# Lag products at the end of block 2, h transposed over blocks 3 and 4, the down product in block 4, and tables of parts and squares where ScalarE is idle

## The chip, the cores and the metric

The kernel runs on the 8 cores of one Trainium2 chip, each with one batch row of the input, the same program on each and no traffic between them. The time is the device time of the slowest core in microseconds. The engines are named as the profile names them: PE (TensorE, PEld its weight loads), DVE (VectorE), ACT (ScalarE), POOL (GpSimd), SP (SyncE). Each works through its own queue in order; an instruction that waits for a semaphore holds everything behind it on that engine.

## The reference, cut to what matters

```python
xn = layernorm(x)                                    # x: 8 x 512 x 128
k_real, v = xn @ Wk, xn @ Wv                         # 512 x 1024: 16 heads of 64
k = exp(1j * 10 * k_real); rotors = exp(1j * t * freqs)
out_pos   = real(cumsum(v * rotors) * conj(rotors)) / sqrt(t + 1)
out_assoc = real(cumsum(v * conj(shift(k, 1))) * k) / sqrt(t + 1)
s = (out_pos * gate0 + out_assoc * gate1) @ Wo       # 512 x 128
h = gelu(ternary(w_up) @ (xn / rms(xn)))             # 512 x 512
g = silu(ternary(w_down) @ (h / (rms(h) + 1e-8)))    # 512 x 128
return x + s * g
```

`ternary(w)` is the sign of w where |w| is over half the mean of |w|, and zero elsewhere.

## The kernel before, in words

The 1024 channels are cut into 8 blocks of 128 (c = 0 to 7). For each block PE makes the keys and the values (128 channels x 512 positions, three float32r products each: high times high, high times low, low times high), ACT turns the keys into sines and cosines (`key_trig`, `whole`), DVE binds them with the values and scans over time (`bind_even`, `bind_odd` L367, `scan_assoc`, `sum_odd` L378), POOL multiplies by the probe and adds (`probe_assoc` L264, `sum_probed` L270), and PE projects the result with Wo into `ps_out` (`project_summed` L712). That is the association path.

The position path works on sums of four positions ("parts"). A position index p is one block of channels in it, and the table `POSITION_AT` says in which block it is done: block 3 does p = 3 and 4, block 5 does p = 6 and 7, blocks 6 and 7 none. Its chain for each p is: `value_sums(p)` on PE, `outer_scaled(p)` on ACT (L554), `chunk_weights(p)`, `bind_pos`, `scan_pos` on DVE (L337 to L353), `turn_back(p)` (L252) and `y_sum(p)` (L258, L259) on POOL, and `project_parts(p)` on PE (L704), which also wants the weight table `part_weights(p)` that ACT makes (L561). `value_sums(p + 1)` writes the PSUM bank that `chunk_weights(p)` and `outer_scaled(p)` read, so it waits for them. After p = 7 ACT copies the projected parts out of PSUM (L666), PE spreads them over the output (`spread`, L766) and adds the last association products; DVE then gates, adds x, and two transfers store the result.

What lies a few positions back is handled apart: `lag_products` and `project_lags` (L734, nine products into `ps_out`).

The feed-forward path shares the queues. DVE finds the ternary weights in block 3 (`ternary` L392, after `sign` on ACT, L573). PE makes four tiles of h (`up`), ACT applies Gelu (`hidden`, which uses q, the inverse rms of xn), PE transposes the tiles (`h_back`, L752), ACT copies them to SBUF (`copy_h`, L586), and PE does `down` (L759, 16 products, 32 passes). For the rms of h, ACT squares each tile with a running sum (`squares`, L582) and divides (L657), POOL takes the root (L320), ACT adds epsilon (L664), DVE inverts, and ACT applies Silu to what `down` left.

The order of all of this is written out by hand in one loop over the blocks per engine. In the kernel before, PE has all four `h_back` at the end of block 4 and `project_lags` and `down` at the end of block 5; ACT has the tables of p = 3 and 4 in block 2, four `copy_h` and one `squares` in block 4, three `squares` and the mean (L657) in block 5, then the tables of p = 6 and 7; POOL takes the inverse of the input rms (L282) early and the root of the hidden mean square (L320) at the end of block 5, behind `y_sum(7)`.

Of the kernel before, what the change touches and what calls it, by code (L numbers as in the profile page):

```python
# [22 lines left out]
R = 4  # L23
# [65 lines left out]
def build(nc, x, params, w_k, w_v, w_v_t, w_o, w_up_t, w_down_t, out):  # L89
    ctx = ExitStack()  # L90
    with ctx:
# [142 lines left out]
        def _(pool):  # L234
# [37 lines left out]
            def input_rms():  # L272

                nc.gpsimd.tensor_tensor(sd, var, half, ALU.pow).then_inc(s_q, 1)
                pool.wait_ge(s_rstd, 1)
                pool.wait_ge(s_q, 1)
                nc.gpsimd.tensor_tensor(rms, sd, rstd, ALU.mult).then_inc(s_q, 1)
                pool.wait_ge(s_q, 2)
                nc.gpsimd.tensor_tensor(rms, rms, rms_eps, ALU.add).then_inc(s_q, 1)
                k_low(0)  # L280
                pool.wait_ge(s_q, 3)
                nc.gpsimd.tensor_tensor(q, rms, neg_one, ALU.pow).then_inc(s_q, 1)  # L282
# [17 lines left out]
            input_rms()  # L300
            k_low(1)
# [6 lines left out]
            for c in range(CB - 1):  # L308
                probe_assoc(c)
                sum_probed(c)  # L310
                for p in POSITION_AT[c]:
                    turn_back(p)
                    y_sum(p)
                if c == 0:
                    k_low(2)
                if c == 1:
                    v_low(2)
                if c == 5:
                    pool.wait_ge(s_hms, 1)
                    nc.gpsimd.tensor_tensor(h_rms[:, 1, :], h_rms[:, 0, :], half, ALU.pow).then_inc(s_hroot, 1)  # L320
# [189 lines left out]
        def _(act):  # L510
# [64 lines left out]
            def hidden(r):  # L575
                act.wait_ge(s_up, r + 1)
                nc.scalar.activation(h[:, r, :], ps_ff[r % 2], ACT.Gelu, scale=q[:, r:r + 1]).then_inc(s_gelu, 1)
# [40 lines left out]
            for c in range(CB):  # L618
# [15 lines left out]
                if c == 2:  # L634
                    part_weights(3)
                    part_weights(4)
                    rotor_abs(2)
                    rotor_trig(2)
                    sign(0)
                    sign(1)  # L640
                if c == 3:
                    hidden(0)
                    hidden(1)
                    outer_scaled(POSITION_AT[3][1])
                    hidden(2)
                    outer_scaled(POSITION_AT[4][0])
                    hidden(3)
                    nc.scalar.activation(warm[:, :], warm[:, :], ACT.Silu)
                if c == 4:
                    for r in range(R):  # L650
                        copy_h(r)
                    squares(0)
                if c == 5:
                    for r in range(1, R):
                        squares(r)
                    act.wait_ge(s_hss, R)
                    nc.scalar.mul(h_rms[:, 0, :], h_sum[:, :], 1.0 / FF).then_inc(s_hms, 1)  # L657
                if c + 1 < CB and c != 3 and POSITION_AT[c + 1]:
                    outer_scaled(POSITION_AT[c + 1][0])
                if c + 1 in (1, 2, 5, 6, 7):  # L660
                    part_weights(c + 1)
                if c == 6:
# [7 lines left out]
        def _(pe):  # L670
# [75 lines left out]
            def h_back(r):  # L746
                if r < 2:
                    pe.wait_ge(s_gelu, r + 3)
                else:
                    pe.wait_ge(s_hT, r - 1)  # L750
# [41 lines left out]
            for c in range(CB):  # L792
# [13 lines left out]
                if c == 3:  # L806
                    up(0)
                    up(1)
                if c:
                    for p in POSITION_AT[c - 1]:  # L810
                        project_parts(p)
                for p in POSITION_AT[c][1:]:
# [5 lines left out]
                if c == 0:  # L818
                    lag_products(1).then_inc(s_lag, 1)
                if c == 3:  # L820
                    up(3)
                if c == 4:
                    for r in range(R):
                        h_back(r)
                if c == 5:
                    project_lags()
# [35 lines left out]
```

## Time and profile before

| | us |
|---|---|
| median of 3 runs | 80.87 (80.05 to 80.87) |
| the profiled execution, whole | 80.65 |
| its span on the slowest core (7) | 78.9 |
| spans of the eight cores | 77.3 to 78.9 |

Busy on the slowest core: PE 62.6 us (79%), DVE 61.9 (78%), POOL 60.7 (77%), ACT 54.7 (69%). No engine is full and all four are near each other: the time is made by the waits between them. In slices of one fortieth of the span (1.97 us), in tenths:

```profile
PE   3999795599996867945999359998929999969800
DVE  2199677999999989896889999899366799992160
ACT  3306787299998599999999579605897996094000
POOL 6738986995999999999709988999895869990000
PEclk9999999999999999999579995699999999999998
```

Each digit is the busy share of a slice; PEclk is the clock granted to TensorE, in tenths of its full speed. On this core it falls to about half twice, near 37 to 41 us and near 47 to 51 us. The four rows of engines show no engine at 9 throughout. The difference of 1.75 us between the execution and its span is start and end outside the instructions, and is taken as fixed below.

### The profile page before, as it was taken

The numbers are of one execution on the slowest core, as the hardware profiler recorded it, in microseconds if no ns is written. First come the engines' busy times: TensorE is split into PE (matmuls) and PEld (weight loads), VectorE is DVE, ScalarE is ACT, GpSimd is POOL, SyncE is SP. The second block draws the span as 40 slices with busy tenths as digits, with TensorE's granted clock in tenths as the row PEclk, the third lists the DMA queues.
The fourth block names the chain that finished last, engine by engine and source line by source line (L and its number), as shares of the span: only waits on it lengthen the run. The fifth ranks groups of instructions, "written<-read, shape, count | busy, mean of one in ns | idle before, by whom it ended". The sixth has DMA issues, their size and how long they took to land.

```text
span 78.9 us, 1127 instructions; the slowest of 8 cores (77.3 to 78.9 us)
## 1 busy us (share of the span) xinstructions
PE 62.6 (79%) x303; PEld 47.1 (60%) x303; DVE 61.9 (78%) x139; ACT 54.7 (69%) x136; POOL 60.7 (77%) x69
## 2 busy tenths in 40 slices
PE   3999795599996867945999359998929999969800
PEld 1335572375653746914985227986918999769700
DVE  2199677999999989896889999899366799992160
ACT  3306787299998599999999579605897996094000
POOL 6738986995999999999709988999895869990000
PEclk9999999999999999999579995699999999999998
DMA  1368999400000000000000000000000000000004
GB/s 15 127 158 249 249 245 298 127 3 0 0 4 0 0 4 8 0 0 0 0 0 0 0 0 4 0 0 0 0 0 8 0 4 0 0 0 0 0 10 123
DMA packets 4166, 3.23 MB, mean 41 GB/s; under 512 B 320, under 2 KB 3392, under 8 KB 4160
## 3 DMA queue, kind: packets, MB, share of 16 engines
q1 hardware_dynamic: 4016, 3.15, 14.3%
q8 instruction: 2, 0.03, 0.2%
q14 instruction: 4, 0.03, 0.2%
q10 hardware_dynamic: 144, 0.02, 0.2%
HBM read 2.90 MB, written 0.26 MB: 40 GB/s over the span
## 4 chain that ended last, share of the span: by engine, by line
PE 39%; ACT 21%; DVE 20%; POOL 9%; issue 7%; DVEq 0%; ACTq 0%
PE psum L682 8%; PE psum L673 8%; PE psum L712 7%; ACT w_part L561 6%; PE psum L704 6%; PE psum L759 5%; POOL assoc L264 3%; DVE assoc L374 3%; PE psum L766 3%; DVE turn_r L327 2%; ACT turn_n L538 2%; DVE psum L367 2%; DVE assoc L378 2%; POOL assoc L270 2%; ACT trig L548 2%
## 5 line engine op out<-in xcount | busy, mean ns | idle before, releaser
L264 POOL TENSOR_TENSOR assoc<-assoc,trig 128x1024 f32<-128x1024 f32 x7 | 16.6, 2375 | 3.3 <-DVE assoc L378 3.3
L252 POOL TENSOR_TENSOR turned<-pos_s,rot 128x512 f32<-128x512 f32 x8 | 10.2, 1280 | 2.3 <-DVE pos_s L353 1.8
L712 PEld LDWEIGHTS psum<-wo,assoc 128*128 128x128 f32 x64 | 10.1, 227 | 0.7
L374 DVE TENSOR_TENSOR_SCAN assoc<-psum,assoc 128x255 f32<-128x255 f32 x16 | 10.1, 672 | 0.0
L561 ACT ACTIVATE w_part<-wo,coef 128x128 f32<-128x128 f32 x32 | 10.0, 400 | 0.0
L712 PE MATMUL psum<-wo,assoc 128*128 128x128 f32 x64 | 10.0, 310 | 0.0
L270 POOL TENSOR_TENSOR assoc<-assoc 128x512 f32<-128x512 f32 x7 | 9.3, 1333 | 0.6
L704 PE MATMUL psum<-w_part,y 128*128 128x256 f32 x32 | 8.0, 384 | 1.4 <-ACT w_part L561 1.4
L337 DVE SCALAR_TENSOR_TENSOR psum<-psum,rot,outer 128x128 f32<-128x128 f32 x16 | 4.9, 355 | 4.1 <-ACT outer L554 3.0
L682 PE MATMUL psum<-xnT_hi,wv_hi 128*128 128x512 f32 x8 | 4.2, 523 | 3.9 <-DVE psum L367 3.9
L673 PE MATMUL psum<-warm_pe 128*128 128x512 bf16 x16 | 6.2, 574 | 1.2 <-DVE warm_pe L427 1.2
L704 PEld LDWEIGHTS psum<-w_part,y 128*128 128x128 f32 x32 | 5.7, 190 | 2.2 <-issue 1.6
L538 ACT ACTIVATE turn_n<-psum 128x512 int32<-128x512 f32 x8 | 4.7, 590 | 3.2 <-PE psum L682 3.2
L367 DVE SCALAR_TENSOR_TENSOR psum<-psum,par,trig 128x512 f32<-128x512 f32 x8 | 6.0, 754 | 0.5
L359 DVE SCALAR_TENSOR_TENSOR assoc<-psum,par,trig 128x510 f32<-128x510 f32 x8 | 5.9, 741 | 0.5 <-ACT trig L548 0.5
L327 DVE SCALAR_TENSOR_TENSOR turn_r<-psum,turn_n 128x512 f32<-128x512 f32 x8 | 5.5, 682 | 1.1 <-ACT turn_n L538 1.1
L245 POOL TENSOR_TENSOR w_lag<-wo,coef 128x1536 f32<-128x1536 f32 x2 | 5.5, 2764 | 1.0 <-DVE coef L400 1.0
L554 ACT ACTIVATE outer<-psum,rot 128x128 f32<-128x128 f32 x16 | 5.0, 367 | 1.8 <-PE psum L682 1.8
L682 PE MATMUL psum<-xpd_hi,wv_hi 128*128 128x512 f32 x8 | 4.5, 562 | 1.6 <-DVE psum L337 1.2
L378 DVE TENSOR_TENSOR assoc<-psum,assoc 128x512 f32<-128x512 f32 x8 | 5.5, 690 | 0.2
L726 PE MATMUL psum<-w_lag,wvt 128*128 128x384 f32 x16 | 5.5, 485 | 0.0
L682 PE MATMUL psum<-xnT_hi,wk_hi 128*128 128x512 f32 x8 | 3.8, 480 | 1.9 <-DVE turn_r L327 1.4
(129 smaller groups left out, 165.4 us busy)
## 6 DMA issues: line engine op xcount, KB each, us to landing
wk_in<-w_k_dram SPq DMA_DIRECT2D x2, 256.0 KB, 5.9
wv_in<-w_v_dram SPq DMA_DIRECT2D x2, 256.0 KB, 4.9
wo<-w_o_dram SPq DMA_DIRECT2D x1, 512.0 KB, 6.8
wvt<-w_v_t_dram SPq DMA_DIRECT2D x1, 512.0 KB, 8.4
xt<-x_dram SPq DMA_DIRECT2D x1, 256.0 KB, 2.8
wu_in<-w_up_t_dram SPq DMA_DIRECT2D x1, 256.0 KB, 6.5
wd_in<-w_down_t_dram SPq DMA_DIRECT2D x1, 256.0 KB, 6.8
out_dram<-res SPq DMA_DIRECT2D x2, 128.0 KB, 2.2
```

The lines of the kernel that those rows point to most:

```text
L252: nc.gpsimd.tensor_tensor(turned[:, :, :, :], pos_s[:, c % 2, :, :].unsqueeze(2).broadcast_to((P, 2, 2, NL)), chunk_rotors(c).unsqueeze(1) ...
L264: nc.gpsimd.tensor_tensor(rows, rows, trig[:, c % NT, :, :], ALU.mult).then_inc(s_aprobe, 1)
L270: nc.gpsimd.tensor_tensor(rows[:, COS, :], rows[:, COS, :], rows[:, SIN, :], ALU.add).then_inc(s_asummed, 1)
L327: nc.vector.scalar_tensor_tensor(turn_r[:, c % 2, :], ps_k, TURNS, turn_n[:, c % 2, :], ALU.mult, ALU.subtract).then_inc(s_r, 1)
L367: nc.vector.scalar_tensor_tensor(ps_assoc, ps_v[:, L:T].unsqueeze(1).broadcast_to((P, 2, L)), gate_assoc[:, c:c + 1], trig[:, c % NT, :, 0 ...
L374: nc.vector.tensor_tensor_scan(row, ps_assoc[:, j, 0:L - 1], row, 0.0, ALU.add, ALU.add).then_inc(s_ascan, 1)
L378: nc.vector.tensor_tensor(assoc[:, c % NP, :, ODD, :], ps_assoc, assoc[:, c % NP, :, EVEN, :], ALU.add).then_inc(s_asum, 1)
L561: nc.scalar.mul(w_part[:, c, n, :], wo[:, c, :], coef[:, c, n:n + 1]).then_inc(s_wpart, 1)
L673: nc.tensor.matmul(ps_k, warm_pe[:, 0:P], warm_pe[:, :], start=True, stop=True)
L682: last = nc.tensor.matmul(out, w[w_part][:, c * P:(c + 1) * P], data[x_part][:, :], start=(n == 0), stop=(n == 2))
L704: last = nc.tensor.matmul(ps_parts[:, side * 2 * DM:(side + 1) * 2 * DM], y[:, c % NY, side, :], w_part[:, c, 2 * side:2 * side + 2, :].re ...
L712: last_product = nc.tensor.matmul(ps_out[:, 2 * a + e, :], rows[:, j, :].rearrange("p (l a) -> p a l", a=2)[:, a, :], wo[:, c, :], start=( ...
```

## The change

It moves instructions and changes three waits; no arithmetic changes.

- PE: `project_lags` from block 5 to the end of block 2. `h_back(0)` to the end of block 3; `h_back(1)` into block 4 ahead of `project_parts(3)`, `h_back(2)` and `h_back(3)` behind `project_parts(4)`; `down` from the end of block 5 to the end of block 4. `h_back(1)` no longer needs a copy of another tile; the later ones keep their wait for the copy two tiles back.
- ACT: the table of p = 4 from block 2 to block 3, between `hidden(2)` and `outer_scaled(5)`; `copy_h(0)` to block 3, ahead of the load of the Silu table; the table of p = 5 right behind the copies of block 4; `squares(0)` and `squares(1)` at the end of block 4; `squares(2)`, `squares(3)` and the mean stay in block 5.
- POOL: the inverse of the input rms from the start to the end of block 2, and the root of the hidden mean square from behind `y_sum(7)` to a place ahead of `turn_back(6)` in block 5.

```diff
@@ POOL
-                k_low(0)
-                pool.wait_ge(s_q, 3)
-                nc.gpsimd.tensor_tensor(q, rms, neg_one, ALU.pow).then_inc(s_q, 1)
...
             input_rms()
+            k_low(0)
             k_low(1)
...
                 probe_assoc(c)
                 sum_probed(c)
+                if c == 5:
+                    pool.wait_ge(s_hms, 1)
+                    nc.gpsimd.tensor_tensor(h_rms[:, 1, :], h_rms[:, 0, :], half, ALU.pow).then_inc(s_hroot, 1)
                 for p in POSITION_AT[c]:
                     turn_back(p)
                     y_sum(p)
...
-                if c == 5:
-                    pool.wait_ge(s_hms, 1)
-                    nc.gpsimd.tensor_tensor(h_rms[:, 1, :], h_rms[:, 0, :], half, ALU.pow).then_inc(s_hroot, 1)
+                if c == 2:
+                    pool.wait_ge(s_q, 3)
+                    nc.gpsimd.tensor_tensor(q, rms, neg_one, ALU.pow).then_inc(s_q, 1)
@@ ACT
             def hidden(r):
+                if r == 0:
+                    act.wait_ge(s_q, 4)
                 act.wait_ge(s_up, r + 1)
...
                     part_weights(3)
-                    part_weights(4)
                     rotor_abs(2)
...
                     hidden(2)
+                    part_weights(4)
                     outer_scaled(POSITION_AT[4][0])
                     hidden(3)
+                    copy_h(0)
                     nc.scalar.activation(warm[:, :], warm[:, :], ACT.Silu)
                 if c == 4:
-                    for r in range(R):
+                    for r in range(1, R):
                         copy_h(r)
-                    squares(0)
+                    part_weights(5)
                 if c == 5:
-                    for r in range(1, R):
+                    for r in range(2, R):
                         squares(r)
                     act.wait_ge(s_hss, R)
                     nc.scalar.mul(h_rms[:, 0, :], h_sum[:, :], 1.0 / FF).then_inc(s_hms, 1)
+                    part_weights(6)
                 if c + 1 < CB and c != 3 and POSITION_AT[c + 1]:
                     outer_scaled(POSITION_AT[c + 1][0])
-                if c + 1 in (1, 2, 5, 6, 7):
+                if c < 2:
                     part_weights(c + 1)
+                if c == 4:
+                    squares(0)
+                    squares(1)
+                if c == 5:
+                    part_weights(7)
@@ PE
             def h_back(r):
-                if r < 2:
-                    pe.wait_ge(s_gelu, r + 3)
-                else:
-                    pe.wait_ge(s_hT, r - 1)
+                pe.wait_ge(s_gelu, min(r + 3, R))
+                need(pe, s_hT, r - 1)
...
+                if c == 4:
+                    h_back(1)
                 if c:
                     for p in POSITION_AT[c - 1]:
                         project_parts(p)
+                if c == 4:
+                    h_back(2)
+                    h_back(3)
...
+                if c == 2:
+                    project_lags()
                 if c == 3:
                     up(3)
+                    h_back(0)
                 if c == 4:
-                    for r in range(R):
-                        h_back(r)
-                if c == 5:
-                    project_lags()
                     down()
```

How the queues read. First PE, from `project_summed(3)` in block 4 up to `value_sums(7)` in block 5 (a row is a line, an operation and its shape; `xN` counts equal instructions in a row). Before, with `down` (wd,hT) still further on:

```order
L712 MATMUL psum<-wo,assoc 128x128 x4
L704 MATMUL psum<-w_part,y 128x256 x4
L682 MATMUL psum<-xpd_hi,wv_hi 128x512
L682 MATMUL psum<-xpd_lo,wv_hi 128x512
L682 MATMUL psum<-xpd_hi,wv_lo 128x512
L752 MATMUL psum<-signed,h 128x128 x16
L682 MATMUL psum<-xnT_hi,wv_hi 128x512
L682 MATMUL psum<-xnT_lo,wv_hi 128x512
L682 MATMUL psum<-xnT_hi,wv_lo 128x512
L712 MATMUL psum<-wo,assoc 128x128 x4
L704 MATMUL psum<-w_part,y 128x256 x2
L682 MATMUL psum<-xpd_hi,wv_hi 128x512
```

Now, from the same `project_summed(3)`:

```order
L722 MATMUL psum<-wo,assoc 128x128 x4
L760 MATMUL psum<-signed,h 128x128 x4
L714 MATMUL psum<-w_part,y 128x256 x4
L760 MATMUL psum<-signed,h 128x128 x8
L692 MATMUL psum<-xpd_hi,wv_hi 128x512
L692 MATMUL psum<-xpd_lo,wv_hi 128x512
L692 MATMUL psum<-xpd_hi,wv_lo 128x512
L767 MATMUL psum<-wd,hT 128x128 x16
L692 MATMUL psum<-xnT_hi,wv_hi 128x512
L692 MATMUL psum<-xnT_lo,wv_hi 128x512
L692 MATMUL psum<-xnT_hi,wv_lo 128x512
L722 MATMUL psum<-wo,assoc 128x128 x4
```

Four of the 16 transposes have left the stretch for block 3, the other 12 stand around the parts, and `down` now stands ahead of `values(6)`, `project_summed(4)`, `project_parts(5)` and `value_sums(7)`.

Second POOL, in block 5, from `probe_assoc(5)` to `probe_assoc(6)`. Before:

```order
L264 TENSOR_TENSOR assoc<-assoc,trig 128x1024
L270 TENSOR_TENSOR assoc<-assoc 128x512
L252 TENSOR_TENSOR turned<-pos_s,rot 128x512
L258 TENSOR_TENSOR y<-turned 128x128
L259 TENSOR_TENSOR y<-turned 128x128
L252 TENSOR_TENSOR turned<-pos_s,rot 128x512
L258 TENSOR_TENSOR y<-turned 128x128
L259 TENSOR_TENSOR y<-turned 128x128
L320 TENSOR_TENSOR h_rms<-h_rms,small 128x4
L264 TENSOR_TENSOR assoc<-assoc,trig 128x1024
```

Now:

```order
L264 TENSOR_TENSOR assoc<-assoc,trig 128x1024
L270 TENSOR_TENSOR assoc<-assoc 128x512
L311 TENSOR_TENSOR h_rms<-h_rms,small 128x4
L252 TENSOR_TENSOR turned<-pos_s,rot 128x512
L258 TENSOR_TENSOR y<-turned 128x128
L259 TENSOR_TENSOR y<-turned 128x128
L252 TENSOR_TENSOR turned<-pos_s,rot 128x512
L258 TENSOR_TENSOR y<-turned 128x128
L259 TENSOR_TENSOR y<-turned 128x128
L264 TENSOR_TENSOR assoc<-assoc,trig 128x1024
```

The root has gone from behind the position path of p = 6 and 7 to a place ahead of it.

## Rows read from the trace of the kernel before

**Rows 1.** Spans and mean granted clock by core.

```profile
core 5: 77.3 us, clock 0.995
...
core 7: 78.9 us, clock 0.952
```

**Rows 2.** Windows, core 7: length, busy by engine, granted clock, DMA.

```profile
47.00:51.00 4.00, 3.83 (x13) 3.29 (x14) 3.76 (x9) 3.59 (x7) 3.42 (x5) 0.57 0.01 2
```

**Rows 3.** The chain of waits, core 5: start, us, what.

```profile
33.59 2.34 ACT w_part L561 x8
...
52.07 0.45 PE psum L752 x4
```

**Rows 4.** Timeline of DVE, core 5: start, us, work, [idle before <-releaser].

```profile
37.75 0.75 DVE L392 SCALAR_TENSOR_TENSOR wu<-h,wthr,psum 128x512 fp32r<-128x512 f32 x1 [0.99 <-ACT psum L573]
...
62.11 0.76 DVE L367 SCALAR_TENSOR_TENSOR psum<-psum,par,trig 128x512 f32<-128x512 f32 x1
```

**Rows 5.** Timeline of PE, core 5, blocks 3 to 6.

```profile
36.23 0.50 PE L682 MATMUL psum<-xnT_hi,wv_hi 128*128 128x512 f32 x1 [1.91 <-DVE psum L367]
...
47.08 0.50 PE L682 MATMUL psum<-xnT_hi,wv_hi 128*128 128x512 f32 x1 [0.89 <-DVE psum L367]
...
48.56 1.09 PE L712 MATMUL psum<-wo,assoc 128*128 128x128 f32 x8
49.49 1.89 PE L704 MATMUL psum<-w_part,y 128*128 128x256 f32 x8
...
51.91 1.03 PE L752 MATMUL psum<-signed,h 128*128 128x128 f32 x8
...
57.39 1.10 PE L704 MATMUL psum<-w_part,y 128*128 128x256 f32 x4 [1.43 <-ACT w_part L561]
58.14 0.58 PE L682 MATMUL psum<-xpd_hi,wv_hi 128*128 128x512 f32 x1
...
60.26 3.74 PE L759 MATMUL psum<-wd,hT 128*128 128x128 f32 x32
63.76 0.48 PE L682 MATMUL psum<-xnT_hi,wv_hi 128*128 128x512 f32 x1
...
65.46 1.89 PE L704 MATMUL psum<-w_part,y 128*128 128x256 f32 x8
```

**Rows 6.** Timeline of ACT, core 5, blocks 3 and 5.

```profile
45.76 0.63 ACT L554 ACTIVATE outer<-psum,rot 128x128 f32<-128x128 f32 x2 [1.33 <-PE psum L682]
...
59.22 0.63 ACT L554 ACTIVATE outer<-psum,rot 128x128 f32<-128x128 f32 x2 [0.41 <-PE psum L682]
59.74 0.63 ACT L582 ACTIVATE h_sq<-h 128x512 f32<-128x512 f32 x1
...
60.55 0.63 ACT L582 ACTIVATE h_sq<-h 128x512 f32<-128x512 f32 x1
...
62.12 0.21 ACT L657 ACTIVATE h_rms<-h_sum 128x4 f32<-128x4 f32 x1
```

**Rows 7.** Timeline of POOL, core 5, blocks 3 to 5.

```profile
41.13 2.38 POOL L264 TENSOR_TENSOR assoc<-assoc,trig 128x1024 f32<-128x1024 f32 x1 [2.26 <-DVE assoc L378]
...
47.55 1.29 POOL L252 TENSOR_TENSOR turned<-pos_s,rot 128x512 f32<-128x512 f32 x1 [0.50 <-POOL y L259]
...
59.53 1.29 POOL L252 TENSOR_TENSOR turned<-pos_s,rot 128x512 f32<-128x512 f32 x1
60.90 0.46 POOL L258 TENSOR_TENSOR y<-turned 128x128 f32<-128x128 f32 x1
...
64.23 1.02 POOL L320 TENSOR_TENSOR h_rms<-h_rms,small 128x4 f32<-128x4 f32 x1
```

**Rows 8.** Timeline of DVE, core 5, before block 0.

```profile
10.21 0.69 DVE L327 SCALAR_TENSOR_TENSOR turn_r<-psum,turn_n 128x512 f32<-128x512 f32 x1 [1.09 <-ACT turn_n L538]
10.94 1.06 DVE L425 SCALAR_TENSOR_TENSOR trig<-turn_r 128x512 f32<-128x512 f32 x1
```

**Rows 9.** Timeline of POOL, core 5, before block 0.

```profile
10.01 1.44 POOL L241 TENSOR_TENSOR wv_lo<-wv_in,wv_hi 128x128 fp32r<-128x128 f32 x2
```

## The prediction

> **What bounds the kernel now.** I read the spans of the cores first. The slowest core has 78.9 us and a mean clock of 0.952, another has 77.3 us and 0.995, with the same program [rows 1]. The stretch that holds the difference shows in the windows: core 7 ran from 47 to 51 us at a granted clock of 0.57, which is mostly the lower of the two levels, 1.2 GHz [rows 2]. So two things must be forecast: how long the work takes on a core whose clock stays at 2.4 GHz, and how much the slowest of eight loses to the clock. I work on core 5 for the first. A measurement of this kernel can tell about 1% from no change.
>
> Next the chain of waits and the timelines of core 5. Block 3 opens with a chain on ACT: eight table products (p = 3 and 4) of 2.34 us stand ahead of the signs [rows 3], and DVE waits 0.99 us for these at the ternary weights [rows 4]. In block 5, PE stops 1.43 us for the table of p = 5 before `project_parts(5)`, and only then can make `value_sums(7)`, at 58.14 [rows 5]; the second position sum of the block hangs on it. From there PE runs without a pause through the lags, `down` and the parts to 67.35 (65.46 + 1.89) [rows 5], and the copy, the spread and the last products follow. The end is thus PE's, and two things lie in its way that the change removes: a wait and 4.7 us of lags and `down`.
>
> **The change part by part.**
>
> Start: POOL loses the inverse (1.0 us, priced by its like, the root of 1.02 [rows 7]) ahead of `k_low(1)` and `v_low`. The two `v_low` end at 11.45 [rows 9], and a DVE operation that reads SBUF alone takes 1.06 us beside them, while one of the same 512 elements that reads PSUM takes 0.69 [rows 8]. With `v_low` 0.6 us earlier this could take 0.69: up to 0.4 us, on the path, since ACT and `bind_even(0)` wait for it. If the slow operation is slow by itself, nothing. I take -0.3, nearer the upper end, as the excess ends with the POOL row within 0.6 us. The Trainium skill (GPSIMD Engine Reference, section 8, Key points) says that GpSimd shares its SBUF interfaces with VectorE and that they contend when a VectorE instruction has two SBUF inputs; by it the term would be the whole 0.4, and the 1.06 agrees.
>
> The inverse itself now stands where POOL idled 2.26 us before `probe_assoc(3)` [rows 7]; even with DVE 0.99 earlier, 1.27 is left for 1.0 us. Covered. Gelu needs it about a microsecond later still. Cost 0, or 0.1 if that cover shrinks.
>
> Lags: nine products, 1.24 us (60.26 less 59.02, by the spacing of `value_sums(7)`, 58.14 + 0.88), go into a pause of 1.91 us [rows 5]. Cost 0; `values(4)` is late next, if the pause were shorter than 1.24.
>
> Table of p = 4: half of 2.34 is 1.17 us off ACT's chain, which is more than DVE's wait, so DVE gains all 0.99 and is then itself the bound of block 3. The table costs 1.17 us later, in block 3, where ACT waited 1.33 us for `value_sums(5)` [rows 6]. Covered there. `copy_h(0)` adds about 0.5 us before the Silu table, which ACT's lead in block 4 pays.
>
> Blocks 4 and 5 on PE: `values(5)` starts 0.99 earlier, at 46.09. Then, at the spacings of rows 5:
>
> - values, keys, `project_summed(3)`, parts 3 and 4, `value_sums(6)`: 51.91 - 47.08 = 4.83
> - three `h_back`, 0.45 each [rows 3]: 1.35
> - `down`: 63.76 - 60.26 = 3.50
> - `values(6)`, half of 48.56 - 47.08: 0.74
> - `project_summed(4)`, 49.49 - 48.56: 0.93
> - `project_parts(5)`, 58.14 - 57.39: 0.75
>
> That is 12.10 us without a pause, and `value_sums(7)` starts at 58.19, against 58.14. So the 0.99, the 1.43 and the transposes' old pauses are all spent on having `down` in front: the gain at this point is -0.05. ACT keeps up (the last copy ends about when `value_sums(6)` does); if it did not, `down` would wait for it, and everything behind with it.
>
> Block 5 on POOL: this is the term that I think decides. The root is now ahead of `turn_back(6)` and waits for the mean, which ACT makes behind `outer_scaled(7)`. That starts 1.08 us after `value_sums(7)` (59.22 - 58.14), now 59.27. Two squares follow instead of three: the mean stood at 62.12 and is one square, 0.81 (60.55 - 59.74), earlier plus 0.05: 61.36 [rows 6]. It ends at 61.57 and POOL, idle since its sum of block 5, takes the root until 62.6. `turn_back(6)`, at 59.53 before [rows 7], starts at 62.6: 3.1 us later. Then 1.37 to `y_sum(6)` (60.90 - 59.53), 0.88 for it, 0.50 of wait between a `y_sum` and the `turn_back` right behind it [rows 7], and 1.37 and 0.88 again: y(7) is there at 67.6. `project_parts(7)` takes 1.10 [rows 5], so the parts end at 68.75 against 67.35: **+1.4**. If the wait of 0.50 does not show, +0.9. All that PE was relieved of (4.74 us) becomes a pause in which it waits for y. The rest of the end is the same work: copy, spread, last products. DVE and POOL finish their last block at the times before (`bind_odd(6)` again near 62.1 [rows 4]) and POOL's last sum is near 71.5, before PE asks for it.
>
> Sum without any loss to the clock: 77.3 - 0.3 + 1.4 = 78.4 us of span.
>
> The clock. In the kernel before it cost the slowest core 78.9 - 77.3 = 1.6 us [rows 1], and the drop at 47 us came after pauses of PE in block 3. The lags fill the earlier pause (the drop near 37 cost nothing anyway). Those of block 3 stay: they are waits for DVE's `chunk_weights`, which keep their distances; only `h_back(0)`, 0.45 us, is added. And the stretch behind them, 12.10 us on PE without slack, now sets the end. So the loss of the slowest core returns in part: between 0 and 1.6, I take 1.1, nearer to the whole, since the added transpose takes 0.45 off the last pause of 0.89 [rows 5] but the pauses before it stay. Sum: 78.9 - 1.6 - 0.3 + 1.4 + 1.1 = 79.5, and with the 1.75 outside the span **81.25 us**, taken as 81.3. The profiled execution had 80.65, 0.2 below the median of 80.87; against that median it is +0.5%: no change that can be told.
>
> **The rivals.**
>
> *The clock holds* (faster). The lags and `h_back(0)` keep TensorE busy enough that no core drops before `value_sums(7)`. For it: the first pause shrinks from 1.91 to 0.7. Against: the 1.2 us pauses between the value sums of block 3 stay. Span 78.4, with the bounds of the start and of the 0.50 wait 77.8: 79.6 to 80.2 us. Chance 0.22.
>
> *A lower clock at the end* (slower than before). PE has nothing from 59.1 to the end of `bind_odd(6)` at 62.9 (62.11 + 0.76 [rows 4]), 3.8 us, and about 2 us more before y(7). Before, the same stretch was dense and ran at full clock. If the clock drops there and is still low when the spread begins, the closing products of both weights and parts pay what core 7 paid, 1.0 to 1.6 us, on top of some loss in block 4: 82.2 to 82.9 us. It decides from the point where the low level reaches past y(7), at 67.6; if it falls and comes back before, it costs nothing, as PE waits there anyway. Chance 0.25. The Trainium skill (TensorE: Matmul & The Clock Gate, Part 1) says that the throttled level is the default and that activity releases it; by that rule this rival's drop would come in every run, and only its return would be in question.
>
> *The order saves nothing at block 3.* If DVE is held at the ternary weights by something else (the signs need the lag remainder and the threshold, both long there), 0.99 is not gained and the PE train starts later: 82.2 us. Chance 0.08.
>
> *The forecast*: PE's train and POOL's root take the gain, 80.8 to 81.8 us. Chance 0.45.
>
> **How the numbers follow.** 81.3 is the likeliest case. The range 79.8 to 82.6 leaves out the lower third of the first rival and the last part of the second, some 0.2 together. Faster by over 1% is under 80.06: most of the first rival, 0.18. Slower by over 1% is over 81.68: the second and third rival and the upper edge of the forecast, 0.37. Within 1%: 0.45. The forecast's own range reaches 0.1 over that limit.
>
> **What would show it.** In the profile after: DVE's wait at the ternary weights gone; the lags inside the pause before `values(4)`; PE without a pause from `values(5)` to `value_sums(7)`, which starts within 0.3 us of 58.2 on a core at full clock; POOL idle about 3 us between its sum of block 5 and the root, with the mean as releaser; `turn_back(6)` near 62.6; PE idle twice, near 59 to 63 and before the last parts; spread at about 69.4. Wrong would be a `turn_back(6)` before 61, or an end on DVE or POOL rather than on PE, or a clock at one level on all cores.

## The result and the profile after

| | before | after |
|---|---|---|
| median | 80.85 us (79.79 to 81.59, 17 runs) | 81.35 us (81.05 to 83.08, 17 runs) |
| profiled execution | 80.65 | 81.37 |
| slowest span | 78.9 (core 7) | 79.7 (core 3) |

The ratio is 1.0102, with a 95% interval of 1.0071 to 1.0133. The change costs 0.8 us by the ratio and 0.5 us by the medians. Ratios here leave out the runs that a lower clock made clearly slower, and medians count all runs, so the two can differ by some tenths of a microsecond. Some work has left places where it was waited for, and PE is idle longer than before.

Spans and mean granted clock by core, after:

```profile
core 0: 79.2 us, clock 0.957
core 1: 78.4 us, clock 0.971
core 2: 79.4 us, clock 0.950
core 3: 79.7 us, clock 0.954
...
core 6: 78.4 us, clock 0.972
```

Before, core 5 kept its clock (0.995) and had 77.3 us [rows 1]. Now no core does, and the eight stand within 1.3 us. Two rows of the page, over 40 slices of the slowest core's span, show where (PE's busy share and the granted clock in tenths):

```profile
PE   3995795799994686996985779999991099969800
PEclk9999999999999999999999999999999555699998
```

PE is nearly idle in two slices, 60 to 64 us, and the clock falls to half there. Before it fell near 47 us [rows 2]. The timeline of PE on core 1 (start, us, work, [idle before <-releaser]) from block 4 to the spread:

```profile
45.99 0.50 PE L692 MATMUL psum<-xnT_hi,wv_hi 128*128 128x512 f32 x1 [0.46 <-DVE psum L368]
...
52.34 3.84 PE L767 MATMUL psum<-wd,hT 128*128 128x128 f32 x32
...
57.65 1.03 PE L714 MATMUL psum<-w_part,y 128*128 128x256 f32 x4
58.33 0.58 PE L692 MATMUL psum<-xpd_hi,wv_hi 128*128 128x512 f32 x1
...
63.11 0.50 PE L692 MATMUL psum<-xnT_hi,wv_hi 128*128 128x512 f32 x1 [3.74 <-DVE psum L368]
...
64.08 1.91 PE L722 MATMUL psum<-wo,assoc 128*128 128x128 f32 x8
65.78 2.75 PE L714 MATMUL psum<-w_part,y 128*128 128x256 f32 x8
69.21 2.05 PE L774 MATMUL psum<-parts,signed 128*128 128x128 f32 x16 [0.68 <-ACT parts L676]
```

Between `values(5)` at 45.99 and `value_sums(7)` at 58.33 nothing is waited for; the stops at the table of p = 5 (1.43) and ahead of `values(5)` (0.89) of [rows 5] are gone or shorter. Then PE waits 3.74 us for `bind_odd(6)`. The eight products of L722 behind that take 1.91 us, where the same eight take 1.10 at 56.72.

The timeline of POOL on core 1, its block 5, answers to [rows 7]:

```profile
57.23 1.27 POOL L270 TENSOR_TENSOR assoc<-assoc 128x512 f32<-128x512 f32 x1
61.77 1.02 POOL L311 TENSOR_TENSOR h_rms<-h_rms,small 128x4 f32<-128x4 f32 x1 [3.27 <-ACT h_rms L661]
62.77 1.28 POOL L252 TENSOR_TENSOR turned<-pos_s,rot 128x512 f32<-128x512 f32 x1
...
65.14 1.27 POOL L252 TENSOR_TENSOR turned<-pos_s,rot 128x512 f32<-128x512 f32 x1
```

POOL waits 3.27 us for the mean, and both `turn_back` wait behind the root. y(7) is there at 67.35 (66.90 + 0.45). The last parts (1.13, the time of four on an idle PE) and the copy (0.68) put the spread at 69.2, as observed. So on core 1 the root sets the end, and the low clock, over by then, costs nothing. On core 3 it does cost; PE again:

```profile
63.73 0.79 PE L692 MATMUL psum<-xnT_hi,wv_hi 128*128 128x512 f32 x1 [3.73 <-DVE psum L368]
...
65.17 1.91 PE L722 MATMUL psum<-wo,assoc 128*128 128x128 f32 x8
66.88 2.91 PE L714 MATMUL psum<-w_part,y 128*128 128x256 f32 x8
70.46 2.05 PE L774 MATMUL psum<-parts,signed 128*128 128x128 f32 x16 [0.68 <-ACT parts L676]
```

Here y(7) is ready at 67.97 and by the same sum the spread could start at 69.78; it starts at 70.46, because from 63.73 PE works without a stop and still isn't through. That is 0.68 us for the clock. The other 0.62 by which y(7) is later than on core 1 is not the clock's, which is at its upper level there until 62 us. It comes from the start, where POOL waits longer on core 3 for the transfer of Wo (first core 1, then core 3):

```profile
13.24 5.49 POOL L245 TENSOR_TENSOR w_lag<-wo,coef 128x1536 f32<-128x1536 f32 x2 [1.94 <-DMA wo<-w_o_dram]
```

```profile
13.88 5.49 POOL L245 TENSOR_TENSOR w_lag<-wo,coef 128x1536 f32<-128x1536 f32 x2 [2.48 <-DMA wo<-w_o_dram]
```

PE then waits for POOL's next part of the key weights until 25.90 on core 1 and 26.53 on core 3. By the same sum the tail's low clock cost 1.15 us on core 7 (69.21 against 70.36) and 1.14 on core 0 (68.86 against 70.00). The windows of core 3 give the clock of this stretch (length, busy by engine, granted clock, DMA):

```profile
57.00:62.00 5.00, 2.99 (x18) 2.33 (x16) 3.40 (x9) 2.46 (x8) 2.06 (x2) 1.00 0.00 0
...
63.00:66.00 3.00, 2.27 (x7) 1.98 (x8) 2.93 (x5) 1.75 (x7) 2.78 (x5) 0.50 0.00 0
66.00:69.00 3.00, 3.00 (x12) 2.59 (x11) 2.96 (x6) 0.00 (x0) 2.92 (x4) 0.51 0.00 0
```

0.50 is the lower level, 1.2 GHz. In windows of half a microsecond, cores 0, 3, 5 and 7 have it from 62 us until 68.5 or 69, cores 1 and 6 from 63.5 to 67.5, and cores 2 and 4 twice: from 44 to 47.5 and from 64.5 to 68. On the last two the first drop delays everything by about 1 us: their root starts at 62.70 and 62.72, against 61.48 to 62.40 on the others.

Last, DVE on core 1, which the prediction had at its old times in block 5:

```profile
56.92 0.75 DVE L360 SCALAR_TENSOR_TENSOR assoc<-psum,par,trig 128x510 f32<-128x510 f32 x1 [1.40 <-PE psum L692]
...
60.13 0.62 DVE L338 SCALAR_TENSOR_TENSOR psum<-psum,rot,outer 128x128 f32<-128x128 f32 x2 [1.03 <-ACT outer L555]
...
62.30 0.76 DVE L368 SCALAR_TENSOR_TENSOR psum<-psum,par,trig 128x512 f32<-128x512 f32 x1
```

The 1.40 is a wait for `values(6)`, which now stands behind `down`, and the 1.03 hangs on `value_sums(7)` through `outer_scaled(7)`. The second is not new. The kernel before has it on core 5, where `value_sums(7)` was as late for want of the table of p = 5:

```profile
59.94 0.62 DVE L337 SCALAR_TENSOR_TENSOR psum<-psum,rot,outer 128x128 f32<-128x128 f32 x2 [1.06 <-ACT outer L554]
```

At 45.17 DVE was 1.09 us earlier than in the kernel before (46.26); at 62.30 it is no longer ahead of 62.11 [rows 4].

### The profile page after: what moved, and what is told of

Same layout as the page of the kernel before. It is cut to its first block, busy times and chain, and to the rows that moved or that the text cites. A ratio compares the mean times of both kernels' runs of the same rounds, so it can differ in the third digit from the quotient of the medians.

```text
span 79.7 us, 1130 instructions; the slowest of 8 cores (78.4 to 79.7 us)
## 1 busy us (share of the span) xinstructions
PE 61.3 (77%) x303; PEld 46.1 (58%) x303; DVE 64.2 (81%) x139; ACT 54.5 (68%) x136; POOL 60.9 (76%) x69
## 4 chain that ended last, share of the span: by engine, by line
PE 31%; DVE 20%; POOL 16%; DMA 15%; issue 8%; ACT 4%; SPq 1%; DVEq 1%
DMA wo<-w_o_dram 12%; PE psum L722 8%; PE psum L692 7%; POOL w_lag L245 7%; PE psum L714 7%; PE psum L767 5%; DMA xt<-x_dram 4%; DVE assoc L375 3%; POOL assoc L264 3%; DVE psum L368 3%; PE psum L774 3%; DVE pos_s L354 2%; DVE prod L347 2%; DVE assoc L379 2%; DVE psum L338 2%
## 5 line engine op out<-in xcount | busy, mean ns | idle before, releaser
L264 POOL TENSOR_TENSOR assoc<-assoc,trig 128x1024 f32<-128x1024 f32 x7 | 16.6, 2377 | 0.4 <-DVE assoc L379 0.4
L722 PEld LDWEIGHTS psum<-wo,assoc 128*128 128x128 f32 x64 | 9.4, 213 | 0.5
L270 POOL TENSOR_TENSOR assoc<-assoc 128x512 f32<-128x512 f32 x7 | 9.3, 1324 | 0.6
L722 PE MATMUL psum<-wo,assoc 128*128 128x128 f32 x64 | 9.4, 298 | 0.0
L714 PE MATMUL psum<-w_part,y 128*128 128x256 f32 x32 | 9.0, 419 | 0.0
L714 PEld LDWEIGHTS psum<-w_part,y 128*128 128x128 f32 x32 | 6.5, 217 | 0.9
L692 PEld LDWEIGHTS psum<-xnT_hi,wv_hi 128*128 128x128 f32 x8 | 1.6, 201 | 7.6 <-DVE psum L368 7.3
L683 PE MATMUL psum<-warm_pe 128*128 128x512 bf16 x16 | 5.0, 483 | 1.2 <-DVE warm_pe L428 1.2
```

Of the source, the lines that this page charges most:

```text
L264: nc.gpsimd.tensor_tensor(rows, rows, trig[:, c % NT, :, :], ALU.mult).then_inc(s_aprobe, 1)
L270: nc.gpsimd.tensor_tensor(rows[:, COS, :], rows[:, COS, :], rows[:, SIN, :], ALU.add).then_inc(s_asummed, 1)
L692: last = nc.tensor.matmul(out, w[w_part][:, c * P:(c + 1) * P], data[x_part][:, :], start=(n == 0), stop=(n == 2))
L714: last = nc.tensor.matmul(ps_parts[:, side * 2 * DM:(side + 1) * 2 * DM], y[:, c % NY, side, :], w_part[:, c, 2 * side:2 * side + 2, :].re ...
L722: last_product = nc.tensor.matmul(ps_out[:, 2 * a + e, :], rows[:, j, :].rearrange("p (l a) -> p a l", a=2)[:, a, :], wo[:, c, :], start=( ...
```

## The experiments

Three things lie in the same stretch: the root, the lower clock, and `down` ahead of `values(6)`. The first five runs part the first two.

### e1: the root alone put back

```diff
-                if c == 5:
-                    pool.wait_ge(s_hms, 1)
-                    nc.gpsimd.tensor_tensor(h_rms[:, 1, :], h_rms[:, 0, :], half, ALU.pow).then_inc(s_hroot, 1)
                 for p in POSITION_AT[c]:
                     turn_back(p)
                     y_sum(p)
+                if c == 5:
+                    pool.wait_ge(s_hms, 1)
+                    nc.gpsimd.tensor_tensor(h_rms[:, 1, :], h_rms[:, 0, :], half, ALU.pow).then_inc(s_hroot, 1)
```

> The changed kernel with one step undone: POOL takes the root of the hidden mean square behind y_sum(7) again, not ahead of turn_back(6). Theory root: the wait of turn_back(6) for the mean sets when the parts of p = 7 can be projected; then y(7) comes 2.9 us sooner (67.4 to 64.5 on core 1) and the end moves 2 us, to 79.2 us against 81.35. Theory clock: from 62 to 68.6 us PE runs at the lower clock on four cores and works through values(7), project_summed(5) and the parts without a pause (63.7 to 69.8 on core 3), so that an earlier y(7) is not used there: 81.2 us on the slowest core, and only the cores whose clock is back at 67 gain some 0.8 us.

Measured: 81.19 us (80.68 to 81.73), 1.0061 of the kernel before (1.0012 to 1.0111). Only 0.16 us come back by the medians, 0.3 by the ratios, and the intervals overlap. On core 0 y(7) is now ready at 64.90, but PE's stretch is slow from 63.55 on:

```profile
63.55 0.80 PE L692 MATMUL psum<-xnT_hi,wv_hi 128*128 128x512 f32 x1 [3.74 <-DVE psum L368]
...
66.69 2.87 PE L714 MATMUL psum<-w_part,y 128*128 128x256 f32 x8
70.24 2.05 PE L774 MATMUL psum<-parts,signed 128*128 128x128 f32 x16 [0.68 <-ACT parts L676]
```

With the root out of the way the clock holds the end at nearly the same place. The pause of 3.74 us is there too: it is no effect of the root.

### e2: the pauses of PE filled with idle products

Fourteen bf16 products that nobody reads stand behind `value_sums(7)`, eight more ahead of `project_parts(7)`.

```diff
+                        if p == 7:
+                            warm_up(8)
                         project_parts(p)
...
+                if c == 5:
+                    pe.wait_ge(s_n, CB)
+                    pe.wait_ge(s_r, CB)
+                    warm_up(14)
```

> The changed kernel with 14 idle bf16 products on PE behind value_sums(7) and 8 between project_parts(6) and project_parts(7), 3.0 and 1.7 us at full clock, into the bank of the keys, which nobody reads any more; the root stays where the change put it. Theory clock: the pause goes, the clock stays at 2.4 GHz in the tail, and the slowest core ends as the best one does, less its slow parts: 80.2 to 80.4 us. Theory root alone: y(7) is late all the same, at 67.4, and nothing moves: 81.2 to 81.4 us.

Measured: 81.45 us (80.82 to 82.24), 1.0098 (1.0048 to 1.0147). In the profiled execution (80.82) no core drops in the tail. On core 0 the root still sets the end: y(7) at 67.71, last parts at 68.09, spread at 69.79. Between the first two the eight idle products hold the parts back by 0.38 us, so this run understates the clock by up to that much. What it gives alone is at most a few tenths, and nothing that can be told.

### e3 and e5: both

e3 has both edits. 

> Both edits together, the root behind y_sum(7) and the idle products. If root and clock are each one bound of the same stretch, neither alone gives the whole and both together do: 79.0 to 79.3 us. If the root alone is the bound: the same as with the root moved alone. If the clock alone is: the same as with the idle products alone, 80.3 us.

Measured: 81.05 us (80.50 to 81.46), 1.0046 (1.0008 to 1.0083). The run doesn't decide, by my design of it: on core 0 y(7) was ready at 65.43, but the eight idle products stood ahead of its parts until 68.40. e5 leaves those out and keeps the fourteen of the first pause. 

> The changed kernel with the root behind y_sum(7) and 14 idle products in the first pause only. In the run with both pauses filled, the 8 products ahead of project_parts(7) held it until 68.4 us though y(7) was there at 65.4, so that run could not show what the earlier y(7) is worth. Theory root and clock together (each is a bound of the same stretch): parts end at about 66.5, the spread starts at 67.2 on a core at full clock against 69.2, 79.2 to 79.6 us. If the order of POOL is worth nothing even at full clock: 81.0 us.

Measured: **78.95 us** (78.85 to 79.14), 0.9756 (0.9709 to 0.9803). PE on core 2:

```profile
59.02 3.20 PE L683 MATMUL psum<-warm_pe 128*128 128x512 bf16 x14
62.91 0.50 PE L692 MATMUL psum<-xnT_hi,wv_hi 128*128 128x512 f32 x1 [0.70 <-DVE psum L368]
...
64.65 1.89 PE L714 MATMUL psum<-w_part,y 128*128 128x256 f32 x8
67.22 2.05 PE L774 MATMUL psum<-parts,signed 128*128 128x128 f32 x16 [0.68 <-ACT parts L676]
```

The root alone gave 0.16 us, the clock alone nothing, both together 2.4 (by the ratios 0.3, nothing and 2.8). That is what two bounds of one stretch look like, each covering the other. It also shows that the low clock came from the pause: the fourteen products change nothing else, and no core of the profiled execution has it between 48 and 75 us.

### e4: the root hoisted in the kernel before

The opposite edit, in the kernel before: only the root moves ahead of `turn_back(6)`.

```diff
                 sum_probed(c)
+                if c == 5:
+                    pool.wait_ge(s_hms, 1)
+                    nc.gpsimd.tensor_tensor(h_rms[:, 1, :], h_rms[:, 0, :], half, ALU.pow).then_inc(s_hroot, 1)
                 for p in POSITION_AT[c]:
                     turn_back(p)
```

> The kernel before with only the root moved ahead of turn_back(6). Theory root: the mean stands behind three squares there and comes at 64.0 on the slowest core, turn_back(6) starts 4.4 us later, y(7) at 70.0, and the parts end at 71.1 instead of 69.0: 82.9 us, 2 us slower than before. If the order of POOL does not matter, because PE is busy with the down product anyway: 80.9 us.

Measured: 83.94 us (83.35 to 84.19), 1.0387 (1.0281 to 1.0492), a microsecond more than expected. On core 0, at full clock, the span is 79.2; POOL idles 2.82 us for the mean, `turn_back(6)` starts at 63.59, 4.1 us later than on core 5 before (4.4 expected), and PE waits 1.23 for y(7). Core 1 shows what else came:

```profile
68.42 1.13 PE L704 MATMUL psum<-w_part,y 128*128 128x256 f32 x4 [1.23 <-POOL y L259]
70.23 3.66 PE L766 MATMUL psum<-parts,signed 128*128 128x128 f32 x16 [0.68 <-ACT parts L666]
```

The spread takes 3.66 us instead of 2.05: after these waits cores 1, 2 and 7 are at the low clock from 70 or 71 us on, where every product is on the path. A wait of PE was priced at its length; here it cost 1.6 us more on those cores. The other five had the same wait (1.22 or 1.23) and no drop behind it.

### e6 and e7: down put back

`down` returns to block 5 behind `value_sums(7)`.

```diff
-                if c == 4:
+                if c == 5:
                     down()
```

> The changed kernel with the down product back at the end of block 5, behind value_sums(7); the lags, the transposes and the root stay where the change put them. Theory queue: down ahead of values(6) is what holds value_sums(7) to 58.3; without it that starts at 55.6, the mean comes at 58.8, y(7) at 64.5, the spread at 66.4, and down itself fits in the pause of PE between 56.3 and 60: 2.9 us off a core at full clock, 78.5 us. If the down product is as well placed in either block: 81.3 us.

Measured: 80.31 us (79.39 to 80.76, 5 runs); no ratio came with it. In the profiled execution seven cores have 75.6 to 76.6 us, the best of them 2.8 below the 78.4 of the changed kernel's best cores. Core 4 has 78.6. It is 1.3 late at `bind_odd(4)` (46.34 against 45.01 on core 3), of which 1.07 is there already at `bind_odd(0)` (16.27 against 15.20), so the low clock that follows, from 16.5 to 20.5, can have added at most 0.26. From 67.5 the clock is low again, and the spread took 3.67 us. The expected gain of 2.9 us holds for a core at full clock, but the expected time of 78.5 missed by 1.8. The runs lie 1.4 us apart, so the time alone does not say what this edit gives.

e7 puts back the root as well. 

> The changed kernel with both steps undone, down in block 5 and the root behind y_sum(7). Theory: with value_sums(7) at 55.6 and y(6) not held by the mean, y(7) is there at 62.0, the parts at 63.7, the spread starts at 64.4, and the end is set by DVE's last products: 76.3 us at full clock, 76.3 to 77.5 with what the clock costs. It would beat both kernels by 4%. If the root is the only thing that matters, no better than the root moved alone, 81.2 us; if down is, 78.5.

Measured: **77.45 us** (76.79 to 78.14), 0.9541 (0.9468 to 0.9613). This beats the changed kernel by 3.9 us and the kernel before by 3.4. On core 2, DVE in block 5 and PE behind it:

```profile
55.75 0.74 DVE L360 SCALAR_TENSOR_TENSOR assoc<-psum,par,trig 128x510 f32<-128x510 f32 x1
...
58.05 0.62 DVE L338 SCALAR_TENSOR_TENSOR psum<-psum,rot,outer 128x128 f32<-128x128 f32 x2
...
60.23 0.76 DVE L368 SCALAR_TENSOR_TENSOR psum<-psum,par,trig 128x512 f32<-128x512 f32 x1
```

```profile
56.70 3.73 PE L767 MATMUL psum<-wd,hT 128*128 128x128 f32 x32
61.04 0.50 PE L692 MATMUL psum<-xnT_hi,wv_hi 128*128 128x512 f32 x1 [0.60 <-DVE psum L368]
...
65.34 2.05 PE L774 MATMUL psum<-parts,signed 128*128 128x128 f32 x16 [0.68 <-ACT parts L676]
```

Both waits of DVE (1.40 and 1.03, or 1.06 before) are gone and `bind_odd(6)` is at 60.23 instead of 62.30. `down` now fills the time in which PE waits for DVE anyway: the pause is 0.60 instead of 3.74, and no core is at the low clock before the last products (core 6 once, from 11 to 15 us). The position of `down` settles DVE's waits and the pause, but not the root: in e6, with the root still ahead, PE waited 1.22 or 1.23 us for y(7) on every core, and core 3 began the spread at 66.48.

### e8 and e10: the table of p = 4 put back ahead of the signs

```diff
                     part_weights(3)
+                    part_weights(4)
...
                     hidden(2)
-                    part_weights(4)
```

e8 does this in the changed kernel. 

> The changed kernel with the table of p = 4 back in block 2. Theory: DVE waits 0.99 us for the signs again, the PE train of block 4 starts that much later, and everything behind it too, since it has no slack up to value_sums(7): 82.3 us. If the 0.99 us were swallowed on the way: 81.35 us.

Measured: 83.36 us (82.69 to 87.37), 1.0271 (1.0193 to 1.0348): 2.0 us by the medians, 1.4 by the ratios, where the wait is 0.99. e10 does the same in e7, where the end is free. 

> The kernel with down and the root put back (77.45 us), and the table of p = 4 back in block 2, ahead of the signs. On the changed kernel this cost 2.0 us (83.36 against 81.35) where the wait at the ternary weights was priced at 0.99. Wait theory: DVE waits 0.9 to 1.0 us at the ternary weights and everything behind is that much later, here where no root and no lower clock stand at the end: 78.4 us. Two-bounds theory: the same, but a longer pause lowers the clock on the slowest core here too, so that it costs about 2 again: 79.4 us. No-wait theory: the 2.0 was all clock, and the wait is covered: 77.5.

Measured: 78.30 us (78.09 to 78.51), 0.9671 (0.9623 to 0.9719): +0.85 against e7 by the medians, +1.05 by the ratios (0.0130 of 80.8). The wait stands in DVE's timeline, core 0 of e10:

```profile
37.54 0.75 DVE L393 SCALAR_TENSOR_TENSOR wu<-h,wthr,psum 128x512 fp32r<-128x512 f32 x1 [0.99 <-ACT psum L574]
```

The same wait of 0.99 is in e8, on top of the two bounds of its end; its cores 1, 2, 5 and 6 are at the low clock for 7 us there, from 63 or 64 on. What the wait itself costs is e10's figure.

### e9, e11 and e12: three more parts, in e7

e9 puts the nine lag products back ahead of `down`.

```diff
-                if c == 2:
-                    project_lags()
...
                 if c == 5:
+                    project_lags()
                     down()
```

> The kernel with down and the root put back (77.45 us), and the nine lag products too: behind value_sums(7) in block 5 and ahead of down, as in the kernel before. What do the lags at the end of block 2 give? Accounting theory: the pause of PE before values(4) is 1.9 us again instead of 0.7 and costs nothing by itself; in block 5 down now ends 1.24 us later, of which the pause of 0.60 before values(7) takes 0.60: +0.64 on PE's last stretch, 78.1 us. Cover theory: the parts wait for y(7) anyway, so all of it lies beside POOL and the time stays at 77.4 to 77.6. Clock theory: without the lags in the pause the clock drops behind it on some core and the slowest pays up to 1.1 more, 78.8 to 79.2.

Measured: 77.81 us (77.63 to 78.80), 0.9610 (0.9545 to 0.9675): +0.36 by the medians, +0.56 by the ratios, near the 0.64 of the accounting but not apart from zero by the intervals. The pause ahead of `values(4)` is back to 1.89 on core 0, and four cores drop behind it, near 36 to 41.5.

e11 puts `squares(0)` ahead of the table of p = 5 and the table behind `outer_scaled(6)`.

```diff
                         copy_h(r)
-                    part_weights(5)
+                    squares(0)
...
                 if c == 4:
-                    squares(0)
+                    part_weights(5)
                     squares(1)
```

> The kernel with down and the root put back (77.45 us), with the table of p = 5 behind squares(0) and outer_scaled(6), as in the kernel before, where PE waited 1.43 us for it. Account of this kernel: the copies end at 52.5, then 0.8 for a square, 0.5 for outer_scaled(6) and 1.28 for the table, which ends near 55.3, where project_parts(5) waits for y(5) until 54.98 anyway: +0.3, and value_sums(7) has some slack to DVE, so 77.5 to 77.8 us. Rival, each wait costs its length: the 1.43 us come back and the time is 78.9. If it is 77.5 the order of the tables of block 4 gave nothing and the gain lies in the table of p = 4 and the lags.

Measured: 77.02 us (76.83 to 78.02), 0.9509 (0.9457 to 0.9561). Nothing is lost, and the 1.43 us of PE do not come back. That wait had its cause further up. In the kernel before ACT's copies began only at 52.54, behind a wait of 2.02 us for PE's transposes, and the table stood behind the copies. In e11 the last copies begin at 51.47 and the table at 53.55, against 55.97. So the wait went away with the earlier transposes, not with the table's place.

e12 puts the inverse back at the start of POOL.

```diff
             k_low(0)
+            pool.wait_ge(s_q, 3)
+            nc.gpsimd.tensor_tensor(q, rms, neg_one, ALU.pow).then_inc(s_q, 1)
             k_low(1)
```

> The kernel with down and the root put back (77.45 us), with the inverse of the input rms back at the start of POOL, behind k_low(0). The prediction had 0.3 us (0 to 0.4) for its move. By the trace after, one DVE operation went from 1.06 to 0.80 us, but another before it from 0.45 to 1.21 as k_low(1) now runs beside it. Theory: the move gave 0.1 to 0.2, and putting it back gives 77.5 to 77.7. Rival 1, the term as predicted: 77.75 to 77.85. Rival 2, the contention costs more than the shift gives: 77.2 to 77.4. A difference under 0.4 us can hardly be told by the time, so the start of bind_odd(0) in the traces decides: 15.2 to 15.3 with the move, 15.4 without it in the theory, 15.6 in rival 1.

Measured: 77.15 us (76.84 to 77.89), 0.9545 (0.9479 to 0.9610): no difference that the time can tell. The starts that I had named don't decide either, since they move with the arrival of the input. The distance from DVE's L421 to `bind_odd(0)` does: 6.44 on core 0 of e7 (8.75 to 15.19), 6.70 on core 0 of e12 (8.72 to 15.42). That is 0.26 us on cores 0, 1 and 7 of e7. On its cores 2 to 5 the distance is 6.63 to 6.65, so there the move gave only about 0.1 (e12 has 6.68 to 6.81 over its cores).

## Why the prediction was right, and where it wasn't

The time came out (81.3 predicted, 81.35 measured), and so did both parts of its sum: 78.4 us of span where the clock costs nothing, measured on cores 1 and 6, and 79.5 on the slowest, measured 79.7. The second is in part luck. One step put its term in the wrong place, and the deeper reason for the loss was only half seen.

- **Start, -0.3.** From L421 to `bind_odd(0)` 6.43 us on core 3 (8.89 to 15.32), against 6.70 before (8.67 to 15.37): -0.27. Right in size on five of the eight cores (6.42 to 6.44). On cores 2, 4 and 5, where `k_low(1)` came later, it is 6.63 or 6.64, a gain of about 0.1. The time of e12 couldn't show it.
- **Lags, 0.** The pause ahead of `values(4)` went from 1.91 to 0.63 to 0.68 on the cores I read. Right.
- **Ternary wait, -0.99 and spent again.** Gone in after, back in e8 and e10. Right, and worth 0.85 to 1.05 where nothing else bounds the end.
- **PE's train, 12.10 us, `value_sums(7)` at 58.19.** 45.99 to 58.33 on core 1 is 12.34, 0.24 more, with a start 0.10 earlier. Right within what was allowed.
- **Root, +1.4.** Root at 61.57 predicted, 61.77 measured on core 1; `turn_back(6)` 62.60 and 62.77; y(7) 67.6 and 67.35, since the wait of 0.50 ahead of the second `turn_back` showed only as 0.14; spread 69.4 and 69.21. Right (the sum of the text gives 68.7 for the end of the parts, where it wrote 68.75). But the prediction said that this term decides. e1 shows that alone it decides next to nothing (-0.16 us), since the clock stands right behind it.
- **Clock, +1.1 in block 4.** The step that failed. A drop in block 4 came on two cores of eight and cost them 1.0 us (79.4 against 78.4). On the other cores the loss came in the tail, behind the pause of 3.74 us that the text had priced as a rival of 0.25 and on top of the forecast: 1.15 us on core 7 and 1.14 on core 0, and on the slowest, core 3, 0.68, with 0.62 more from its late start, for which the sum had no term. That the slowest core came out 1.3 above the best, where the sum had 1.1, is luck; the place was the rival's. That all eight cores dropped there agrees with the rule of the Trainium skill that the prediction set beside this rival (TensorE: Matmul & The Clock Gate, Part 1): a throttled clock is the default and activity lifts it. On cores 1 and 6 it was back before y(7) and cost nothing, the point that the rival named.
- **Why it wasn't 82.2 to 82.9.** The rival added the tail's loss to one in block 4. Two cores had both drops, and they had 79.4, less than core 3 with one: where the root binds until y(7), a drop that is over by then is free.
- **"DVE and POOL finish their last block at the times before."** True to 0.2 us (62.30 against 62.11), for a reason that the prediction lacked. DVE had been 1.09 us ahead and lost it in the wait of 1.40, where the kernel before had one of 0.39, one operation earlier: `down` stood ahead of `values(6)`. It also held `value_sums(7)` at its old time, so that the wait of 1.06 stayed (1.03). Put back, it makes 1.0 us by the medians (e6), 2.8 us of span on the best cores, and 3.9 us together with the root (e7).

The sum of e7 against the kernel before, -3.4 us: 0.85 to 1.05 is the table of p = 4 (e10) and 0.4 to 0.6 the lags (e9, not clear of the noise). The inverse and the place of the table of p = 5 give nothing that the time can tell. About 1.8 to 2.2 us are left for what no run did alone: the transposes and copies of h spread over blocks 3 and 4, the squares, and the 1.6 us that the clock cost the slowest core before [rows 1]. The trace of e7 has `project_parts(5)` 2.4 us earlier (54.98 against 57.39), and the ternary wait accounts for 0.99 of that. How the rest divides between transposes and clock stays open.

## What to carry to other kernels

When two things bound the same stretch, undoing one shows nothing; a single ablation of 0.2 us is no proof that a part is harmless, and the pair has to be undone once. Move filler work (here `down`) to where its engine waits anyway, not ahead of products that another engine is waiting for: look on the other engine for new waits before counting the wait that was removed as won. And a pause of TensorE is to be priced twice: by its length, and by what the products right behind it would cost at the lower clock if they are on the path. The pause of 3.74 us brought the lower level on every core, the wait of 1.23 in e4 on three of eight.

## What the runs showed of the hardware

**The clock.** Behind the pause of 3.74 us the clock fell on all eight cores of the changed kernel, and on none of the profiled e2, where fourteen idle products left 0.70 us of it. At the lower level the eight products of L722 took 1.91 instead of 1.10 us, the eight of L714 3.37 (core 7 of after) instead of 1.89, and the 16 of the spread 3.67 instead of 2.05. Early drops (from 15.5 to 21 us) came on single cores of many kernels: e12 had two, and those cores had the same spans, 74.9 and 75.1, as the rest.

**POOL and DVE.** A DVE operation with two inputs in SBUF waits for a whole POOL operation. DVE and POOL on core 1 of after:

```profile
67.74 2.47 DVE L480 TENSOR_TENSOR last<-assoc,trig 128x512 f32<-128x512 f32 x1
```

```profile
67.31 2.35 POOL L264 TENSOR_TENSOR assoc<-assoc,trig 128x1024 f32<-128x1024 f32 x1
69.74 1.60 POOL L270 TENSOR_TENSOR assoc<-assoc 128x512 f32<-128x512 f32 x1
```

L480 ends at 70.21, 0.55 behind the end of POOL's L264 (69.66); before, the same operation began with L264 all but over and took 0.69. The start term follows the same pattern. Before, the two `v_low` end at 11.45 [rows 9] and DVE's L425 at 12.00 (10.94 + 1.06) [rows 8], again 0.55 behind; after, on core 1, `v_low` ends at 11.29 and L426 at 11.85, which is why it took 0.80 and not the 0.69 that the prediction hoped for at best. The Trainium skill (SBUF — State Buffer, SBUF: two separate sides) says that a VectorE instruction with two SBUF inputs and a GpSimd instruction that reads SBUF exclude each other, and that the one that starts second is blocked for the whole of the first; these rows agree, and POOL pays in turn (L270 takes 1.60 where it takes 1.27 at 57.23). In this kernel none of it lay on the path at the end.
